# Four moves in the last turn of a recommender kernel: a piece to ScalarE, bias rows, order of pieces, last stores

## The diff under test

ScalarE makes the high part of piece 0 (`high_piece(k, 0)`), and VectorE's `high_first` goes. The bias rows of strips 0 and 1 of the last turn are loaded when SyncE is at turn 43, where they were loaded at turns 48 and 49. On ScalarE the pieces of strip 0 are made in the order 0, 2, 1, beginning one step earlier, where they came as 1, 2. The lower rows of the very last strip are stored as two quarters (right, then left) around the upper rows, where the store was one half.

```diff
--- before.py
+++ after.py
@@ -652,7 +652,10 @@
                     load_pool(3)
                 if t + 1 < PLAIN:
                     load_bias(t + 1)
-                if PLAIN <= t + 2 < TURNS:
+                if t == PLAIN - 7:
+                    load_last_bias(0)
+                    load_last_bias(1)
+                if PLAIN + 2 <= t + 2 < TURNS:
                     load_last_bias(t + 2 - PLAIN)
 
 
@@ -996,22 +999,10 @@
                 dve.drain().then_inc(last_scaled, 1)
 
             def low_piece(k, q):
-                if q == 0:
-                    dve.drain()
-                else:
-                    dve.wait_ge(piece_high[q], k + 1)
+                dve.wait_ge(piece_high[q], k + 1)
                 scale = strip_scale[:, k:k + 1]
                 dve.scalar_tensor_tensor(shaped_piece(k, 1, q), piece_source(k, q), scale, shaped_piece(k, 0, q),
                                          ALU.mult, ALU.subtract).then_inc(piece_low[q], 1)
-
-            def high_first(k):
-                t = PLAIN + k
-                dve.wait_ge(strip_in[t % 2], 16 * (t // 2 + 1))
-                if k >= 2:
-                    dve.wait_ge(product_made, made_by[1, k - 2])
-                else:
-                    dve.wait_ge(dense_moved, 12 * NG)
-                dve.tensor_scalar(shaped_piece(k, 0, 0), piece_source(k, 0), strip_scale[:, k:k + 1], None, ALU.mult)
 
             def move_upper_left(k):
                 r = LAST // ROWS + k
@@ -1200,7 +1191,6 @@
                     dve.drain()
                 if n == LAST - 6:
                     scale_last()
-                    high_first(0)
                     low_piece(0, 0)
                 if n == LAST - 3:
                     low_piece(0, 1)
@@ -1208,8 +1198,6 @@
             for k in range(NS + 1):
                 if k < NS:
                     low_piece(k, 2)
-                if k + 1 < NS:
-                    high_first(k + 1)
                 if k > 0:
                     move_upper_left(k - 1)
                     move_lower_right(k - 1)
@@ -1356,14 +1344,15 @@
 
             def high_piece(k, q):
                 t = PLAIN + k
-                if q == 2:
+                if q % 2 == 0:
                     act.wait_ge(strip_in[t % 2], 16 * (t // 2 + 1))
                 else:
                     act.wait_ge(items_summed, 2 * k + (1 if q == 1 else 2))
                 if k >= 2:
-                    act.wait_ge(product_made, made_by[{1: 5, 2: 3, 3: 4}[q], k - 2])
+                    act.wait_ge(product_made, made_by[{0: 1, 1: 5, 2: 3, 3: 4}[q], k - 2])
                 else:
                     act.wait_ge(strip_scaled, NS)
+                    act.wait_ge(dense_moved, 12 * NG)
                 act.activation(shaped_piece(k, 0, q), piece_source(k, q), ACT.Copy, scale=strip_scale[:, k:k + 1])\
                     .then_inc(piece_high[q], 1)
 
@@ -1451,17 +1440,23 @@
                 act.dma_start(out.rearrange("(b p) i -> p b i", p=P)[:, first:first + ROWS, c * W:(c + 1) * W],
                              rows[:, r % ROW_SLOTS]).then_inc(rows_stored[r % ROW_SLOTS], 16)
 
-            def store_last_rows(half):
-
-                if half == 0:
-                    act.wait_ge(upper_left, NS)
-                    act.wait_ge(upper_right, NS)
+            def store_upper_rows():
+
+                act.wait_ge(upper_left, NS)
+                act.wait_ge(upper_right, NS)
+                first = pl.blocks - ROWS
+                act.dma_start(out.rearrange("(b p) i -> p b i", p=P)[:, first:first + 2, (NS - 1) * W:],
+                             rows[:, (LAST // ROWS + NS - 1) % ROW_SLOTS, 0:2]).then_inc(last_stored, 16)
+
+            def store_lower_rows(right):
+
+                if right == 1:
+                    act.wait_ge(lower_right, NS)
                 else:
-                    act.wait_ge(lower_right, NS)
                     act.wait_ge(lower_left, NS)
-                first = pl.blocks - ROWS + 2 * half
-                act.dma_start(out.rearrange("(b p) i -> p b i", p=P)[:, first:first + 2, (NS - 1) * W:],
-                             rows[:, (LAST // ROWS + NS - 1) % ROW_SLOTS, 2 * half:2 * half + 2]).then_inc(last_stored, 16)
+                first, at = pl.blocks - ROWS + 2, (NS - 1) * W + right * HW
+                act.dma_start(out.rearrange("(b p) i -> p b i", p=P)[:, first:first + 2, at:at + HW],
+                              corner(NS - 1, 1, right)).then_inc(last_stored, 16)
 
             act.wait_ge(columns_made, 1)
             act.activation(norm[:, 0:1], ones_f[:, 0:1], ACT.Sigmoid)
@@ -1512,11 +1507,13 @@
                     high_strip(strip_steps["high"][n])
                 if n >= ROWS + 2 and n % ROWS == 2:
                     store_rows(n // ROWS - 1)
+                if n == LAST - 6:
+                    high_piece(0, 0)
+                    seed_first(0)
                 if n == LAST - 5:
-                    seed_first(0)
+                    high_piece(0, 2)
+                if n == LAST - 3:
                     high_piece(0, 1)
-                if n == LAST - 3:
-                    high_piece(0, 2)
 
             for k in range(NS + 2):
                 if 0 < k <= NS:
@@ -1536,6 +1533,7 @@
                         copy_sixth(k)
                     high_piece(k, 3)
                 if k + 1 < NS:
+                    high_piece(k + 1, 0)
                     high_piece(k + 1, 1)
                 if 2 <= k < NS + 1:
                     store_unit(k - 2)
@@ -1544,9 +1542,10 @@
                 if 0 < k < NS:
                     copy_sixth(k)
                 if k == NS:
-                    store_last_rows(0)
-            store_last_rows(1)
-            act.wait_ge(last_stored, 32)
+                    store_lower_rows(1)
+                    store_upper_rows()
+            store_lower_rows(0)
+            act.wait_ge(last_stored, 48)
             for s in range(ROW_SLOTS):
                 act.wait_ge(rows_stored[s], 16 * len(range(s, LAST // ROWS + NS - 1, ROW_SLOTS)))
 
```

## The computation

```python
mask = (sequence_ids != 0)[..., None]                      # 1024 users x 200 ids
seq_emb = jnp.where(mask, item_embeddings[jnp.clip(sequence_ids - 1, 0)], 0.0)
pooled = seq_emb.sum(axis=1) / jnp.maximum(mask.sum(axis=1), 1)
user_rep = pooled @ W_rec.T + b_rec                        # hidden size 512
retrieved = item_embeddings[retrieved_indices].mean(axis=1)    # 50 rows for each user
gate = jax.nn.sigmoid(jnp.concatenate([user_rep, retrieved], axis=1) @ gate_W.T + gate_b)
fused = gate * user_rep + (1.0 - gate) * retrieved
logits = fused @ proj_W.T + proj_b                         # 1024 x 12500, float32
```

## The kernel as it stood

| what | value |
|---|---|
| median of 3 runs | 2126.54 us (2126.31 to 2126.59) |
| profiled execution | 2127.39 us, its span 2125.1 us |
| first and last matmul of the last turn begin | 1883.4 and 2120.4 us |
| busy in the span | PE 96%, DVE 78%, POOL 62%, ACT 44% |
| 1890 to 1895 us | PE 4.14 us busy, PEclk 0.66 |
| 1895 to 1905 us | PE 8.92, DVE 9.91, ACT 6.64, POOL 8.29 us busy, PEclk 1.00 |
| 2010 to 2047 us | PE 37.00, DVE 35.72, ACT 28.96, POOL 29.02 us busy, PEclk 1.00 |
| last stores issued | 2120.36 and 2121.55 us, 500 KB each |

### One profiled run, no edit

One profiled execution on the slowest core, in us unless ns is written; L12 is line 12 of the kernel. 1 busy time (PEld: TensorE's weight loads), 2 busy tenths in 40 slices (PEclk: granted clock), 3 DMA queues, 4 the chain that ended last, 5 costly groups with the idle time before them and its releaser, 6 DMA issues.

```text
span 2125.1 us, 34760 instructions
## 1 busy us (share of the span) xinstructions
PE 2041.3 (96%) x13622; PEld 1149.4 (54%) x13622; DVE 1662.5 (78%) x1771; ACT 942.0 (44%) x1211; POOL 1307.0 (62%) x955
## 2 busy tenths in 40 slices
PE   5669999999999999999999999999999999989999
PEld 4555555555555555444444444444444444458888
DVE  8999999788878878355577777787868875479997
ACT  6866677445444445425321211232221113247776
POOL 6674661888678864756456767667676700057875
PEclk7559999999999999999999999999999999999999
DMA  9999997999899997969669989888989985557776
GB/s 318 333 236 290 282 328 250 315 257 242 243 271 249 251 312 254 330 217 351 215 240 343 314 296 327 274 290 272 334 300 324 383 280 179 173 189 254 261 255 215
DMA packets 222031, 586.98 MB, mean 276 GB/s; under 512 B 21808, under 2 KB 121008, under 8 KB 218544
## 3 DMA queue, kind: packets, MB, share of 16 engines
q1 hardware_dynamic: 91424, 264.21, 36.5%
q0 software_dynamic: 77632, 218.16, 36.3%
q10 hardware_dynamic: 52816, 102.41, 12.7%
HBM read 448.21 MB, written 136.48 MB: 275 GB/s over the span
## 4 chain that ended last, share of the span: by engine, by line
PE 70%; DVE 10%; issue 9%; POOL 6%; ACT 3%; DVEq 2%; DMA 1%; POOLq 0%; ACTq 0%
PE banks_ps L1700 28%; PE banks_ps L1593 24%; PE banks_ps L1575 6%; PE banks_ps L1730 6%; PE banks_ps L1605 5%; POOL gathered L702 4%; DVE counts L1004 2%; ACT counts L1237 2%; DVE row_hots L825 2%; POOL gathered L680 2%; DVE keys L827 2%; DVEq L1000 1%; ACT counts L1231 1%; DVE ring L1027 0%; DMA gathered<-emb,ret_rows 0%
## 5 line engine op out<-in xcount | busy, mean ns | idle before, releaser
L680 POOL DMA_INDIRECT gathered<-emb,ret_rows x460 | 566.5, 1232 | 288.4 <-DVE gathered L870 130.3
L1593 PE MATMUL banks_ps<-mid,ring 128*128 128x512 f16 x3136 | 725.9, 380 | 1.7 <-ACT mid L1255 1.7
L1700 PE MATMUL banks_ps<-counts,keys 128*128 128x500 f16 x2400 | 510.5, 374 | 0.0
L1593 PEld LDWEIGHTS banks_ps<-mid,ring 128*128 128x128 f16 x3136 | 292.6, 98 | 307.8 <-issue 5.2
L702 POOL DMA_INDIRECT gathered<-emb,ret_rows x184 | 349.8, 1901 | 126.7 <-ACT ring L1245 56.2
L1700 PEld LDWEIGHTS banks_ps<-counts,keys 128*128 128x128 f16 x2400 | 231.6, 97 | 269.6 <-DVE counts L916 0.2
L825 DVE TENSOR_TENSOR row_hots<-pair_columns,keys 128x2048 f16<-128x2048 f16 x256 | 313.0, 1223 | 76.2 <-PE banks_ps L1575 73.4
L1575 PE MATMUL banks_ps<-keys,row_hots 128*128 128x98 f16 x4096 | 281.8, 225 | 59.6 <-DVE keys L827 44.7
L1575 PEld LDWEIGHTS banks_ps<-keys,row_hots 128*128 128x128 f16 x4096 | 251.6, 107 | 138.7 <-DVE keys L827 58.0
L1231 ACT ACTIVATE counts<-banks_ps 128x392 uint8<-128x392 f32 x512 | 236.7, 491 | 194.8 <-PE banks_ps L1575 193.4
L1255 ACT ACTIVATE mid<-counts 128x1024 f16<-128x1024 uint8 x196 | 205.9, 1054 | 162.3 <-PE banks_ps L1593 161.7
(11 more groups left out here) (160 smaller groups left out, 1623.0 us busy)
## 6 DMA issues: line engine op xcount, KB each, us to landing
logits<-ring ACTq DMA_DIRECT2D x99, 1000.0 KB, 6.6
ring<-emb_parts SPq DMA_DIRECT2D x147, 512.0 KB, 6.0
counts<-proj_t SPq DMA_DIRECT2D x75, 1000.0 KB, 6.1
counts<-emb SPq DMA_DIRECT2D x14, 1792.0 KB, 10.6
emb_parts<-ring SPq DMA_DIRECT2D x49, 512.0 KB, 6.3
mid<-emb SPq DMA_DIRECT2D x46, 512.0 KB, 8.3
counts<-proj_b SPq DMA_DIRECT2D x50, 250.0 KB, 5.6
gathered<-emb,ret_rows POOLq DMA_INDIRECT x660, 6.4
```

The costliest lines, as they stand in the source:

```text
L680: pool.indirect_dma_start(slots[group][:, a], None, source, column(block, r * SLOT + a))\
L1593: last = pe.matmul(pooled_ps[:, m], ring_v[:, p % RING, c, part, m * P:(m + 1) * P], cvt[:, p % CVT, c], start=(i == 0 and c == 0 and part ...
L1700: last = pe.matmul(banks_ps[:, logit_bank(n), 0:W], fused[g // 2][:, f, k, at_user:at_user + P], strip_parts[:, t % 2, w, k, :], start=(k ...
```

## A guess before measuring

The prediction took TensorE to bound the last turn. Its terms, 1.4 - 0.6 + 2.9 + 0.6 = 4.3 us won, gave 2122.2 us, range 2120.2 to 2124.4.

## Measured

Change in run time: -0.21%.

The changed kernel takes 2121.01 us (median of 11 runs, 2119.20 to 2124.46), against 2126.3 us before (11 runs, 2123.38 to 2127.28). The ratio is 0.9979, with a 95% interval of 0.9971 to 0.9986: 3.0 to 6.2 us faster. The profiled execution took 2124.19 us, its span 2121.7 us.

A forecast was written before the change was run, and what follows sets the result against it.

The forecast's parts named there:

- The bound: Last turn: TensorE sets its length, busy 227.9 us; at most its 6.9 us idle and a piece of the last store can be won.
- GpSimd's sums: Start of the last turn: with the bias there early, the sums come some 6 us earlier, the 7.11 us pause staying.
- The beginning: Strip 1 of the last turn: the matmuls that began at 1894.99 us should begin only some 1.4 us earlier.
- The clock: After the new wait early in the last turn: a dip like the earlier 0.66 would cost about 0.6 us on average.
- VectorE's relief: Last turn past its start: VectorE loses piece 0's high part, 1.1 us per strip; some 2.9 of 3.7 us idle come back.
- The end: Last stores: 4.1 us at 250 GB/s carry two half stores; a quarter less to move is worth 0.6 us.
- The way to slower: Every strip: ScalarE delivers piece 0 late, some 0.4 us waits each time, 25 strips cost 10 us: 2132 us; slower 0.04.

## Review

### Why the prediction was right in sum, and wrong about where the gain comes from

It forecast 2122.2 us, 4.3 us faster than before; measured were 2121.01 us, 5.3 us faster (3.0 to 6.2). Direction and size were right. The main cause is the early loading of the first two bias rows: loaded early in the kernel before, with nothing else changed, they took the last turn from 237.4 to 233.0 us, and the time to 2122.48 us against 2127.44 us beside it. The whole change took the turn to 232.8 us. That the sum came out is in part luck. The early rows had only a share in a beginning forecast 1.4 us shorter, where they alone were worth 4.4 us, and the relief of VectorE was credited with 2.9 us, where with the rows early it was worth 0.8 us; the two errors offset each other.

**The bound.** TensorE was said to bound the last turn, with its 6.9 us of idle time as the most that could be won there. That TensorE bounds it is right: the idle time went to 3.6 us and the turn became 4.6 us shorter. As a ceiling 6.9 us were too few, since matmuls at the lower clock count as busy. Before, two products of 12 matmuls, in a stretch granted at 0.66, took 1.81 and 2.56 us, where the same two took 1.45 and 1.46 us in the changed kernel; the second of them is this row of the kernel before:

```profile
1891.84 2.56 PE L1730 MATMUL banks_ps<-counts,keys 128*128 128x250 f16 x12 [0.27 <-ACT banks_ps L1391]
```

With strip 1's high part made sooner on ScalarE the turn was 6.8 us shorter than before, and 2.8 us of idle time were still left.

- **GpSimd's sums.** Forecast: some 6 us earlier, with the pause of 7.11 us between the first two of them staying. Counted from the first matmul of the turn the second came 6.3 us earlier (3.88 us ahead of it, 2.39 us behind it before), after the same 7.11 us. Right, and this is the gain: ScalarE made the sums' piece and was free when the first product ended, VectorE had its low part done and moved the last logits at once.
- **The beginning.** The stretch from the turn's first matmul to the first product of strip 1 was forecast 1.4 us shorter and was 1.29 us. But two effects lie in that number. The early rows alone shorten it by 3.0 us (11.57 to 8.57 us); the high part that ScalarE now makes behind a store, two seeds, a copy and another piece gives back 1.7 us. The forecast saw both and kept only their sum, so it credited the rows with the smaller part.
- **The clock, mis-sized.** A dip was put at 0.6 us. TensorE was busy 1.78 us of 5 (1890 to 1895 us) around two waits of 1.33 and 2.22 us, and the clock granted over the next ten microseconds was 0.83. The first 30 matmuls there took 4.83 us; at full clock, with that high part made sooner, 84 took 9.28 us, which is 3.3 us for 30. The dip cost 1.5 us.
- **VectorE's relief, the step that failed.** Past the beginning 2.9 us were to come back because VectorE loses an operation of each strip, the largest term of the sum. The waits there went, all of them, VectorE went from 19.82 to 17.33 us busy of 20, and this rest of the turn fell by 3.3 us (225.8 to 222.5 us), with the dip in it. But 1.4 of these the early rows bring alone (224.4 us), and what the relief adds it mostly pays back at the beginning. With the high part put back on VectorE, and all else as changed, the rest was 2.5 us longer and the beginning 1.7 us shorter, so the turn was only 0.8 us longer (233.6 us). With the bias rows late, and all else as changed, the turn was 1.5 us shorter than before, not 4.6. Only when ScalarE made strip 1's high part ahead of the store and the seeds did the relief pay in full: the turn took 230.6 us, 3.0 us less than with VectorE making it, and the kernel 2118.8 us.
- **The end.** 0.6 us were forecast from a last store of a quarter. The forecast had read that 4.1 us carry the two half stores; a quarter of that would be 1.0 us, so the 0.6 us do not follow from it. The end went from 4.3 to 3.9 us; with one half store put back it was 4.2 us, once. Right in kind, too large, and hardly more than the spread of the end with the same stores (3.6 to 3.9 us). The Trainium skill, "DMA: Bandwidth & Descriptors", section "Anatomy of one DMA — SWDGE (gpsimd) path", splits the time of a transfer that GpSimd issues into a fixed part of about 2 us and a part by bytes. This store is issued by ScalarE and follows another one, and the trace agrees in kind: with half the bytes, the time from its issue to the end of the span went only from 3.55 to 3.18 us.
- **The way to slower.** ScalarE was to be late in every strip by 0.4 us. Its added operation took 0.70 us in the mean (0.6 us were forecast), and after the first product of strip 1 TensorE waited for nothing: 2064 matmuls ran in 222.4 us.

What stays open: by the medians the kernel with the high part back on VectorE is 3.0 us slower than the changed one, by the last turn 0.8 us. Its interval (1.1 to 4.9 us under before) allows both. The spans of all runs lie nearer to the turn: in the median 2120.45 us with the high part back and 2119.2 us changed, 1.25 us apart, so more than half of the 3.0 us lies outside the span. Why it does, and why the profiles differ by up to 3 us in where the last turn begins, stays open.

### What to carry to other kernels

Look at what the first of a chain of in-order operations waits for: a small load that lands late held up GpSimd's first sum, and through it ScalarE, VectorE and TensorE. When an operation moves from a full engine to a freer one, read its place in the new engine's order at the first turn, not only the mean load: there the moved operation stood behind work that waits. Compare kernels by the stretch that changed when the rest of the program varies by as much as the gain.

### What the runs showed of the hardware that was not expected

- One elementwise operation of VectorE had two lengths. Before, its high part of 500 columns took 0.47 us where it started at 1927.55 us, with GpSimd idle until 1927.70 us, and 1.28 us at 1937.08 us during one of GpSimd's sums; the mean of 25 was 1.10 us. The Trainium skill, "SBUF — State Buffer", section "Who interferes with whom", says that `tensor_scalar` can contend with GpSimd when it runs in a two-port mode, and that an operation of VectorE with two inputs in SBUF contends with an instruction of GpSimd that reads SBUF. The trace agrees: the low part of 500 columns, with two such inputs, took 0.74 us at 1894.45 us, where GpSimd was idle, and 1.05 us in the mean of the changed kernel.
- TensorE's granted clock fell behind short waits, none of them longer than 2.36 us. With waits of 1.33 and 0.53 us (high part on VectorE) it stayed at 1.00; behind 1.33 and 2.22 us (changed) it was 0.83 over ten microseconds; behind 1.53 and 0.83 us (bias rows late) it was 0.50 and 0.53, the lower level of 1.2 GHz; and before, behind one wait of 2.36 us, it was 0.66 over five.
- GpSimd paused 7.11 us after its first sum, to the hundredth alike in the kernel before, the changed one and the experiments, whenever that sum began. What the pause is was not tried.
